# First relational values as three float32r products; picked contexts, mix rows and tail sums in smaller parts

## The edit

The first layer's normalized rows are turned and split by `turn_in_parts` in a block of its own, as in the second layer; before, `normalize` turned them as float32. `RelationValues` loads weights in 9 pieces of 256 columns through one raw buffer; ScalarE makes the high part, VectorE the low part (`make_low`), the first at its start and the other eight between the maxima at `LOW_AT` = 8, 22, ..., 106. TensorE makes 9 x 10 tiles of 6 x 3 passes. The rows for the maxima are loaded singly into six buffers. The scores are made in three passes too. In the mix the last piece's rows are added tile by tile from its sixth tile on. In the attention the context of every other unit is cut into 7 and 3 tiles around a turn; the bias products stand before the last context; the picked output is handed over in halves. Row sums come with the last addition, and ScalarE sums squares.

```diff
 class RelationValues:
+    WIDTH = 256
+    COUNT = D // WIDTH
...
+    def make_high(self, act, k):
+        act.wait_ge(self.raw_in, 16 * (k + 1))
+        if k >= 2:
+            act.wait_ge(self.made, (k - 1) * NT)
+        act.activation(self.w_parts[k % 2][0][:, :, :], self.raw[:, :, :], ACT.Copy).then_inc(self.high, 1)
+
+    def make_low(self, dve, k):
+        dve.wait_ge(self.high, k + 1)
+        dve.tensor_tensor(self.w_parts[k % 2][1][:, :, :], self.raw[:, :, :],
+                          self.w_parts[k % 2][0][:, :, :].bitcast(F32), op=ALU.subtract).then_inc(self.low, 1)
...
     def tensor(self, pe):
...
-            if n == R * NT - 4:
+            if n >= 4:
+                pe.wait_ge(self.out, n - 3)
+            if n == steps - 4:
                 self.turn_late(pe)
-            for a in range(2):
-                for c in range(KC):
-                    last = pe.matmul(self.out_ps[n % 2][:, a, 0:384], self.hT[:, c, t * TP:(t + 1) * TP],
-                                     self.w_sb[r % 2][:, c, a * 384:(a + 1) * 384], start=(c == 0), stop=(c == KC - 1))
+            for c in range(KC):
+                last = three(pe, self.out_ps[n % 4][:, 0:self.WIDTH], [x[:, c, t, 0:TP] for x in self.parts],
+                             [x[:, c, :] for x in self.w_parts[k % 2]], c == 0, c == KC - 1)
...
     def scalar(self, act):
...
+            if t == 3 and k + 1 < len(self.pieces):
+                self.make_high(act, k + 1)
+            if t == 7 and k + 2 < len(self.pieces):
+                act.wait_ge(self.low, k + 2)
+                self.load_piece(act, k + 2)
...
-            if n == R * NT - 4:
+            if n == steps - 4:
                 self.keep_late(act)
-            if n == R * NT - 2:
+            if n == steps - 2:
                 self.early.scalar(act)
```

```diff
 # greatest, VectorE
+            if single_rows:
+                other.make_low(dve, 0)
...
+                        if single_rows:
+                            if i in LOW_AT:
+                                other.make_low(dve, LOW_AT.index(i) + 1)
+                            if t == 0:
+                                dve.wait_ge(row_in[c % RB], c // RB * 16 + 16)
 # rgat_layers, first layer
-                        hT = sm.sb(f"{tag}_hT", [128, KC, N])
-                        normalize(g, "rg_ln", g.x, h, hT, stats=g.row_stats)
+                        parts = [sm.sb(f"{tag}_hT{j}", [128, KC, NT, TP + 1], FR) for j in range(2)]
+                        normalize(g, "rg_ln", g.x, h, None, stats=g.row_stats)
+                        turn_in_parts(g, f"{tag}_parts", h, parts)
+                        row = [free[:, j * N:(j + 1) * N] for j in range(6)]
 # keys_and_mix, VectorE
-                if t == NT - 1:
-                    dve.wait_ge(dve_took, n + 1)
-                    add_rows(m)
+                if m < PIECES - 1:
...
+                elif t >= 5:
+                    if t == 5:
+                        both_parts(m)
+                    for u in (2 * t - 10, 2 * t - 9):
+                        dve.wait_ge(dve_took, n - t + u + 1)
+                        last = add_rows(m, u)
 # attend_picked, TensorE
+                cut = 7 if i % 2 == 0 else NT
                 turn(i, 0)
                 if i:
-                    context(i - 1)
+                    context(i - 1, 0, cut)
                 turn(i, 1)
-            context(len(units) - 1)
-            pe.wait_ge(ctx_out, len(units))
+                if i and cut < NT:
+                    context(i - 1, cut, NT)
...
+            bias(0)
+            context(len(units) - 1, 0, NT)
+            bias(1)
+            pe.wait_ge(ctx_out, len(units))
 # attend_picked, VectorE
-                dve.tensor_tensor(z_t, z_t, score_ps[t % 2][0:TP, 0:2, 0:384], op=ALU.add).then_inc(added, 1)
-                if t >= 1:
-                    dve.wait_ge(added, t)
-                    row_stats(dve, g, z, t - 1)
+                dve.tensor_tensor_reduce(out=z_t, in0=z_t, in1=score_ps[t % 2][0:TP, 0:2, 0:384], scale=1.0, scalar=0.0,
+                                         op0=ALU.add, op1=ALU.add, accum_out=g.row_sums[:, 1, t:t + 1]).then_inc(added, 1)
+                dve.wait_ge(added, t + 1)
+                dve.tensor_scalar(g.row_sums[:, 0, t:t + 1], g.row_sums[:, 1, t:t + 1], -1.0 / D, None,
+                                  op0=ALU.mult).then_inc(mean_done, 1)
 # attend_picked, ScalarE
+                act.activation(squares, z[:, t, :], ACT.Square, bias=g.row_sums[:, 0, t:t + 1],
+                               accum_out=g.row_sums[:, 1, t:t + 1]).then_inc(squared, 1)
```

More of the change, by code:

```diff
@@ L687, in _ @@
             act.wait_ge(values_out, NT)
+LOW_AT = tuple(range(8, 120, 14))[0:8]
 def greatest(g, tag, heads, group, row, mask_of, ks, qd, ks_low, shifted, score_of=None, beside=None,
-             junk=None, early=None, heads_first=None, early_unit=None):
+             junk=None, early=None, heads_first=None, early_unit=None, single_rows=False):
     CH = ks.shape[2]
@@ L823, in load_masks, with load_single @@
                 sp.dma_start(mask[m % MB][:, :], mask_of(m // NT, m % NT)).then_inc(mask_in[m % MB], 16)
+            def load_single(c):
+                if c >= RB:
+                    n, k = divmod(c - RB, group)
+                    sp.wait_ge(junked, ((n + 1) * NT - 1) * group + k + 1)
+                src = bass.AP(tensor=g.rows_dram.tensor, offset=c * N, ap=[[0, P], [1, N]])
+                sp.dma_start(row[c % RB], src).then_inc(row_in[c % RB], 16)
             def load_rows(n):
@@ L838, in _ @@
             sp.wait_ge(out_done, 16)
-            for n in range(RB - 1):
-                load_rows(n)
+            if single_rows:
+                for c in range(RB):
+                    load_single(c)
+            else:
+                for n in range(RB - 1):
+                    load_rows(n)
             sp.wait_ge(low_done, 1)
@@ L846, in _ @@
                 for t in range(NT if mask else 0):
+                    if single_rows and t == NT - 1:
+                        for c in range(n * group + RB, min(CH, (n + 1) * group + RB)):
+                            load_single(c)
                     if n * NT + t + MB < NG * NT:
                         load_masks(n * NT + t + MB)
-                    if t == 0 and n + RB - 1 < NG:
+                    if not single_rows and t == 0 and n + RB - 1 < NG:
                         load_rows(n + RB - 1)
@@ L901, in _ @@
                     dve.nop().then_inc(heads_first.ready, 1)
-                dve.wait_ge(row_in[n % RB], n // RB * 16 + 16)
+                if not single_rows:
+                    dve.wait_ge(row_in[n % RB], n // RB * 16 + 16)
                 for t in range(NT):
@@ L912, in _ @@
                         far = mask[m % MB][0:TP, :] if mask else g.far_u[:, t, :]
-                        dve.tensor_tensor_reduce(out=junk[i % 2], in0=row[n % RB][0:TP, k, :], in1=far,
+                        of_c = row[c % RB][0:TP, :] if single_rows else row[n % RB][0:TP, k, :]
+                        dve.tensor_tensor_reduce(out=junk[i % 2], in0=of_c, in1=far,
                                                  scale=1.0, scalar=3 * FAR, op0=ALU.subtract, op1=ALU.max,
@@ L1018 @@
 class RelationValues:
-    def __init__(self, s, g, tag, hT, w, b, bias, early):
-        self.g, self.hT, self.w, self.b, self.bias, self.early = g, hT, w, b, bias, early
-        self.bias_in, self.ends_set = s.sem(f"{tag}_bias_in"), s.sem(f"{tag}_ends_set")
[L1027 to L1031, removed]
@@ L1033, in load_w, with __init__ @@
-    def load_w(self, act, r):
-        act.dma_start(self.w_sb[r % 2][:, :, :], self.w[r, :, :].rearrange("(c p) f -> p c f", p=128)
-                      ).then_inc(self.w_in[r % 2], 16)
+    WIDTH = 256
+    COUNT = D // WIDTH
+    def __init__(self, s, g, tag, parts, w, b, bias, early):
+        self.g, self.parts, self.w, self.b, self.bias, self.early = g, parts, w, b, bias, early
+        self.raw = s.sb(f"{tag}_raw", [128, KC, self.WIDTH])
+        self.w_parts = [[s.sb(f"{tag}_w{i}{j}", [128, KC, self.WIDTH], FR) for j in range(2)] for i in range(2)]
+        self.stage = [s.sb(f"{tag}_stage{i}", [P, self.WIDTH]) for i in range(4)]
+        self.out_ps = [s.ps(f"{tag}_out{i}", [TP, 512]) for i in range(4)]
+        self.bias_in, self.ends_set = s.sem(f"{tag}_bias_in"), s.sem(f"{tag}_ends_set")
+        self.raw_in, self.high, self.low = s.sem(f"{tag}_raw_in"), s.sem(f"{tag}_high"), s.sem(f"{tag}_low")
+        self.made, self.out = s.sem(f"{tag}_made"), s.sem(f"{tag}_out_taken")
+        self.sent = s.sems(f"{tag}_sent", 4)
+        self.pieces = [(r, a) for r in range(R) for a in range(self.COUNT)]
@@ new lines, in load_piece @@
+    def load_piece(self, act, k):
+        r, a = self.pieces[k]
+        act.dma_start(self.raw[:, :, :], self.w[r, :, a * self.WIDTH:(a + 1) * self.WIDTH]
+                      .rearrange("(c p) f -> p c f", p=128)).then_inc(self.raw_in, 16)
+    def make_high(self, act, k):
```

(128 more changed lines are left out.)

27 lines of the change are left out of this document (11 added, 16 removed).

## What the kernel has to compute

```python
def rgat_conv(x, W, q, k, b, src, dst, etype, heads, out_ch, n_nodes):   # twice: 4 heads, then 1
    xr = jnp.einsum('nd,rdf->rnf', x, W)          # "relation values", 3 relations
    alpha = jax.nn.leaky_relu(xr[etype, dst] @ q + xr[etype, src] @ k, 0.2)
    m = jax.ops.segment_max(alpha, dst, num_segments=n_nodes)
    e = jnp.exp(alpha - m[dst])
    z = jax.ops.segment_sum(e, dst, num_segments=n_nodes)
    a = e / (z[dst] + EPS)
    ...
# the last block: 188 picked rows attend, the others get a mix
attn_out = ctx @ Wo + bo                          # ctx of 12 heads, picked rows
mix_out = (normed + scores[..., None] * pooled[:, None, :]) @ Wm + bm
merged = jnp.where(attn_mask[..., None], attn_out, mix_out)
h = hidden_states + merged
n2 = _ln(h, g2, b2)                               # needs mean and variance of every row
return h + (_gelu(n2 @ W1 + bf1) @ W2 + bf2)
```

## Baseline

| | before |
|---|---|
| median of 3 runs | 2995.76 us |
| profiled execution, its own time | 2996.08 us |
| its span | 2994.3 us |
| TensorE products busy | 2584.6 us (86%) |
| VectorE busy | 2083.6 us (70%) |
| ScalarE busy | 1281.9 us (43%) |
| GpSimd busy | 312.3 us (10%) |
| granted TensorE clock, mean of the span | 0.915 |

### One profiled run, no edit

How to read it: one execution, slowest core, us unless ns; L and a number is a source line. 1 busy time by engine, 2 the same in 40 slices (tenths; PEclk the granted TensorE clock), 3 DMA queues, 4 the chain that set the end, 5 groups by cost and what they waited for, 6 DMA issues and landing times. The chain is left out here.

```text
span 2994.3 us, 36884 instructions
## 1 busy us (share of the span) xinstructions
PE 2584.6 (86%) x13464; PEld 2064.5 (69%) x13465; DVE 2083.6 (70%) x3005; ACT 1281.9 (43%) x1560; POOL 312.3 (10%) x163
## 2 busy tenths in 40 slices
PE   7877894888856993999999998799999979997989
PEld 3556891333224993555799998699888769895768
DVE  6775899999965556597589987640667787145555
ACT  1573226988820000111577775222656553213511
POOL 0000000000005883000000000430000000000013
PEclk9998557999976996999999999899999989998969
DMA  1567543411005554642745642543544351311012
GB/s 69 131 183 178 150 144 113 197 35 52 17 32 208 192 179 137 224 175 79 223 122 167 180 119 73 173 151 103 169 125 126 115 194 41 85 53 59 1 36 84
DMA packets 160053, 366.34 MB, mean 122 GB/s; under 512 B 23671, under 2 KB 83909, under 8 KB 159010
## 3 DMA queue, kind: packets, MB, share of 16 engines
q1 hardware_dynamic: 120728, 274.54, 30.5%
q10 hardware_dynamic: 35968, 73.97, 7.0%
q0 software_dynamic: 3200, 15.73, 1.5%
HBM read 281.06 MB, written 83.12 MB: 122 GB/s over the span
## 5 line engine op out<-in xcount | busy, mean ns | idle before, releaser
L1600 PE MATMUL gat_acc<-far_u,gat_ft 125*65 125x512 f32 x720 | 285.7, 538 | 57.1 <-DVE far_u L1668 56.7
L1600 PEld LDWEIGHTS gat_acc<-far_u,gat_ft 125*65 125x65 f32 x720 | 93.8, 142 | 245.2 <-issue 152.5
L1060 PE MATMUL rg_out<-rg_w,rg_hT 128*125 128x384 f32 x720 | 232.6, 486 | 0.0
L2197 PE MATMUL rg2a_acc<-rg2a_value_part,rg2a_wts_part 125*125 125x512 f32 x600 | 204.9, 342 | 14.8 <-DVE rg2a_wts_part L1909 11.4
L2198 PE MATMUL rg2a_acc<-rg2a_value_part,rg2a_wts_part 125*125 125x512 f32 x600 | 205.6, 343 | 0.0
L2199 PE MATMUL rg2a_acc<-rg2a_value_part,rg2a_wts_part 125*125 125x512 f32 x600 | 204.1, 340 | 0.0
L1060 PEld LDWEIGHTS rg_out<-rg_w,rg_hT 128*125 128x125 f32 x720 | 135.0, 188 | 96.6
L1635 ACT ACTIVATE far_u<-gat_rows,gat_ks 125x1250 f32<-125x1250 f32 x118 | 156.7, 1328 | 42.3 <-PE gat_acc L1600 33.5
L1648 DVE TENSOR_TENSOR far_u<-far_u,gat_lowb 125x1250 f32<-125x1250 f32 x120 | 174.3, 1453 | 0.4 <-PEq L708 0.4
L1668 DVE SCALAR_TENSOR_TENSOR far_u<-far_u,counts_u 125x1250 f32<-125x1250 f32 x120 | 174.3, 1453 | 0.0
L370 PE MATMUL sums<-src_hot,key_hot 125*125 125x512 bf16 (+1 forms) x618 | 139.4, 356 | 28.5 <-DVE key_hot L305 26.8
(11 more groups left out here) (534 smaller groups left out, 6499.7 us busy)
## 6 DMA issues: line engine op xcount, KB each, us to landing
rg2a_values<-values_dram SPq DMA_DIRECT2D x89, 384.0 KB, 3.2
rg1a_counts<-counts_dram SPq DMA_DIRECT2D x26, 820.3 KB
rg_mask<-far_dram SPq DMA_DIRECT2D x60, 312.5 KB, 3.3
moe_raw<-in_L_ffn_w SPq DMA_DIRECT2D x16, 1152.0 KB, 5.8
relw_chunk<-in_L_gnn_W ACTq DMA_DIRECT2D x36, 384.0 KB, 3.2
gat_rows<-rows_dram SPq DMA_DIRECT2D x10, 1250.0 KB, 5.6
sorted_dram<-gat_zeros SPq DMA_DIRECT2D x30, 384.0 KB, 9.1
values_dram<-rg_stage ACTq DMA_DIRECT2D x30, 384.0 KB, 2.3
```

The source lines that it names most:

```text
L1060: last = pe.matmul(self.out_ps[n % 2][:, a, 0:384], self.hT[:, c, t * TP:(t + 1) * TP], self.w_sb[r % 2][:, c, a * 384:(a + 1) * 384], sta ...
L1600: last = pe.matmul(acc[h % 2][0:WIDTH, b, 0:c1 - c0], ft[:, t, h, :], wts[i % HB][:, c0:c1], start=(t == 0), stop=(t == NT - 1))
L2197: pe.matmul(out, still[0], moving[0], start=first, stop=False)
```

## On the chip

Change in run time: -0.8%.

| | before | after |
|---|---|---|
| median | 2995.72 us (2995.06 to 3001.25) | 2973.32 us (2970.24 to 2976.51) |
| ratio, 95% interval | | 0.992 (0.9907 to 0.9932) |
| profiled execution, its own time | 2996.08 us | 2970.5 us |
| its span | 2994.3 us | 2968.8 us |
| TensorE products busy | 2584.6 us | 2536.1 us |

A forecast was written before the change was run, and what follows sets the result against it. The kernel was taken as one long serial program where only stages the diff touches move, TensorE setting the values' end before and VectorE after. Terms: 18 + 6 + 4 - 7 = 21 us, so 2975 us, range 2960 to 2988.

The forecast's parts named there:

- TensorE's saving in the values: First relational values: 1620 passes of 256 columns at 0.117 us take 190 us instead of 233, 43 us saved.
- Most of it can't be kept: End of first relational values: VectorE ends near 1415, TensorE waits, next stage starts near 1438 instead of 1456.66; 18 us won.
- the chain behind the shifted scores: After the values: turn, store, row loads, ScalarE's and VectorE's first steps, one after another, about 20 us, until now hidden.
- Mix rows: End of the mix: the last rows' sums, done by tiles, end with the queries, 6 us earlier.
- Picked output and row sums: Bias products and half conversions ahead of the picked output, and no aggregates, win 4 us.
- Unequal halves: Attention: the context's last three tiles stand behind a turn, 0.65 us later in each of 11 pairs, 7 us lost.
- The rival side: First relational values: eight splits each find their high part late and stop VectorE, 4 us more, 3007 us; slower 0.03.

## Afterwards

### Why the prediction was right, and where it only came out right

The forecast was 2975 us, 21 us less than before; 22.4 us less were measured. The main cause is the three-pass values: put alone into the kernel before, they made it 12 us faster (2984.2 against 2996.8 us, ratio 0.9959). The rest, by the two traces, is mix rows summed by tiles (7.5 us less), the picked output (3.6 us less) and a granted clock of TensorE that no longer fell in the spreading, the 80 products that carry the picked rows' output to all nodes (10.5 us less), minus the cut contexts (8 to 10 us more). That the total came out within 2 us was partly luck: the forecast gave the values 5 us too much and had nothing for the clock's 10.5 us.

**TensorE's saving in the values.** The forecast read 0.117 us for a pass of 256 columns from the mix, and 43 us saved out of 233. It was 0.120 us, 1549 records in 185.8 us. The step was right. The Trainium skill, FP8 and Floating Point Precision, section TensorE Precision Notes, says that true FP32 takes four passes through the array. The trace agrees roughly: a float32 product of 384 columns took 0.647 us (233 us for 360), 3.7 times the 0.177 us that a float32r product of 384 columns took in the spreading at full clock (14.0 us for 79).

**Most of it can't be kept.** The forecast said that VectorE, with the eight splits of the weights into a high and a low part, would come last, that TensorE would wait about 9 us for the shifted scores, and that 18 us of 43 would be left. The mechanism was right: TensorE waited 6.56 us. When moving the splits to GpSimd made VectorE's chain 11.7 us longer, the next stage started 10.5 us later; with seven splits left out the wait vanished and it started 7.0 us earlier. The gain was 13 us, not 18. The term that was mis-sized is the chain behind the shifted scores, given as about 20 us: it measured 26.3 us (1422.2 to 1448.54). Counted from the normalization, the maxima ended where the forecast had them, so this term holds the error. Two parts of it are seen. After its wait TensorE was at half clock: with seven splits left out and no wait, the same chain took 23.8 us from the turn's start instead of 26.2. And the forecast's list of steps left out the tile of the values that ScalarE takes, by its program, before it copies the turned scores: 4.0 us pass between the turn's end and that copy (2.7 us with the clock full). The two parts overlap. Before the change these steps ran under tiles still to be made, with time to spare, so no row of that trace gave the chain's length.

**Mix rows.** The forecast was 6 us; the time from the last product of mix and queries to the attention's first maximum fell from 12.3 to 4.8 us, 7.5 us. Some 1.5 us of that are the clock's and not the rows'. The first scores ran at half clock before (12 products begun over 3.6 us, behind a wait of 8.0 us) and at full clock after (2.0 us, behind 2.07 us). In two other traces with the rows summed by tiles the clock fell there, and the stretch took 6.2 and 6.4 us, which leaves the 6 us of the forecast.

**Picked output and row sums.** The forecast was 4 us for both. The stretch to the first spreading product lost 3.6 us. The row sums give 1.6 us up to the feed-forward's first reciprocal (3.4 us after the last spreading start instead of 5.0), and nothing is left of it at the end.

**Unequal halves.** In the attention every other context is made in two cuts, seven tiles before a turn and three behind it. The forecast was a loss of 7 us, because VectorE takes the context between its two maxima and ScalarE waits for the second one. With the contexts whole again, the attention's stretch fell from 133.9 to 123.7 us, and VectorE's wait in each of the 11 pairs from 1.69 to 0.83 us, 9.5 us in all. The mechanism was right and the size 8 to 10 us. The stretch scatters by itself: 122.8 to 126.1 us in the three traces with whole contexts, 133.2 to 139.0 us in the five with the cut. The two groups do not meet.

**What the forecast did not have.** The spreading products took 24.5 us before and 14.0 after, and nothing in the forecast touched them. The granted clock was 0.52 there before, nearly all at the lower level of 1.2 GHz, and 1.00 after, at 2.4 GHz. The diff shortened TensorE's wait ahead of them from 2.04 to 1.23 us. With the output handed over whole again and nothing else changed, the wait was 2.03 us, the spreading 24.3 us, and the kernel 13 us slower; with the halves kept and a useless copy making the wait 2.10 us, the profiled execution again spread at half clock for 25.0 us. Ahead of the spreading the eight traces of this case stand in two groups: four with 2.03 to 2.10 us and the clock falling, four with 1.23 us and the clock staying. What is shown by timing, in all ten executions, is that the whole handover costs the time. That the wait alone does it rests on one profiled execution, for the timed median with the useless copy was only 4 us higher than the changed kernel's. Elsewhere a wait of 2.07 us, ahead of the attention's first scores, kept the full clock in four of six traces and lost it in two, both of them traces in which it then fell ahead of the spreading too. Those two executions may have been closer to losing it for another reason. So how often an execution loses the clock at such a wait, and what else decides it, stays open.

**The rival side.** The forecast's way to a slower kernel (3007 us) was that each of the eight splits would find its high part late. In the changed kernel VectorE waited for a high part once, 6.7 us, and that was for the first piece, before the maxima.

### What to carry to other kernels

When one engine of a balanced pair gets faster, look at once at what the other hands over at the end, and size that hand-over with the clock and the loads as they will be after a wait, not as they were while hidden, and with everything that an engine's program puts ahead of its step. Before cutting an operation in two to start something earlier, find who takes its result: here VectorE sat between two maxima and waited for the part that was put off. A wait of 2 us ahead of a dense row of products may cost far more than 2 us, in some executions and not in others; read the granted clock of the stretch behind it, and in more than one trace.

### What the runs showed of the hardware

With the splits on GpSimd, a two-operand operation of 1536 float32 columns took it 3.7 to 4.7 us by the profile, and each of the eight maxima of VectorE beside one (two operands in SBUF) grew from 1.45 to 4.75 us. The Trainium skill, SBUF — State Buffer, section SBUF: two separate sides, says that the port pair which the two engines share is an exclusive lock held for the whole instruction. The trace agrees: all eight of these maxima end 1.3 us after GpSimd's operation (1282.48 + 4.75 against 1285.91 us), nearly the time of one maximum, as if it had waited whole and then run.

TensorE's clock fell behind a wait of only 2.03 to 2.10 us in four traces and then stayed at 1.2 GHz although TensorE was busy without a break: in the kernel before for nearly all of the 25.0 us of the spreading, and it was still there in the 15.6 us after it (0.50), in the feed-forward. Behind another wait, of 2.07 us, it fell in two traces and stayed in four. And it can come back sooner: after the wait of 6.6 us in the values, the passes went from 0.21 to 0.12 us about 5 us later.
